# Three of the four products of the split weights in the expert stage

**Profiler page.** The page is one execution under the profiler, slowest core; times in us unless marked ns, Lnnn a source line. Parts: engine busy times, 40 slices in busy tenths (PEclk is TensorE's granted clock), DMA queues, the critical chain, the costliest instruction groups (busy, mean ns, idle before and its releaser), DMA issues. The chain is left out here.

```text
span 2667.0 us, 41733 instructions
## 1 busy us (share of the span) xinstructions
PE 2371.5 (89%) x15164; PEld 2130.3 (80%) x15164; DVE 1512.0 (57%) x2607; ACT 1276.4 (48%) x2902; POOL 502.6 (19%) x489
## 2 busy tenths in 40 slices
PE   7989898999999999999998989898999585599995
PEld 6878888888888888888887979797888453599995
DVE  5464655555554646464646464646465468477775
ACT  2364645455554546463636363636464331344542
POOL 2001111020202020202010101010101155344443
PEclk9999999999999999999999999999999897799998
DMA  5111101010101010101020101010110330466663
GB/s 193 34 22 38 31 28 35 24 36 23 43 17 43 16 51 9 51 9 51 9 58 3 56 5 54 8 51 13 46 34 17 100 122 1 152 207 217 222 200 120
DMA packets 105586, 163.38 MB, mean 61 GB/s; under 512 B 24640, under 2 KB 35392, under 8 KB 105296
## 3 DMA queue, kind: packets, MB, share of 16 engines
q1 hardware_dynamic: 101328, 149.82, 18.4%
q0 software_dynamic: 4096, 11.02, 1.4%
HBM read 145.02 MB, written 15.79 MB: 60 GB/s over the span
## 5 line engine op out<-in xcount | busy, mean ns | idle before, releaser
L626 DVE TENSOR_TENSOR k<-s_ps,k 64x512 fp32r<-64x512 f32 (+1 forms) x384 | 273.3, 712 | 449.2 <-ACT k L552 443.1
L419 PE MATMUL s_ps<-cT_hi,wkv_lo 128*128 128x256 f32 (+1 forms) x1536 | 452.3, 294 | 30.4 <-issue 30.4
L417 PE MATMUL s_ps<-cT_hi,wkv_hi 128*128 128x256 f32 (+1 forms) x1536 | 459.9, 299 | 8.6 <-DVE cT_lo L621 8.6
L552 ACT ACTIVATE k<-s_ps 64x512 fp32r<-64x512 f32 (+1 forms) x384 | 235.0, 612 | 484.1 <-PE s_ps L419 479.4
L418 PE MATMUL s_ps<-cT_lo,wkv_hi 128*128 128x256 f32 (+1 forms) x1536 | 452.1, 294 | 0.0
L417 PEld LDWEIGHTS s_ps<-cT_hi,wkv_hi 128*128 128x128 f32 x1536 | 302.0, 197 | 47.1 <-issue 31.7
L417 PE MATMUL ve_ps<-wkv_hi,cT_hi 128*128 128x512 f32 (+1 forms) x832 | 336.6, 405 | 0.0
L653 DVE TENSOR_TENSOR v<-ve_ps,v 128x512 fp32r<-128x512 f32 (+1 forms) x208 | 143.8, 691 | 334.1 <-ACT v L589 334.1
L358 POOL TENSOR_TENSOR o<-q 128x64 f32<-128x64 f32 x128 | 40.8, 319 | 1524.3 <-ACT q L569 1524.3
L418 PE MATMUL ve_ps<-wkv_lo,cT_hi 128*128 128x512 f32 (+1 forms) x832 | 327.8, 394 | 0.0
L419 PE MATMUL ve_ps<-wkv_hi,cT_lo 128*128 128x512 f32 (+1 forms) x832 | 327.3, 393 | 0.0
(11 more groups left out here) (201 smaller groups left out, 4475.6 us busy)
## 6 DMA issues: line engine op xcount, KB each, us to landing
w<-in_L_ffn_W_dram SPq DMA_DIRECT2D x64, 1024.0 KB, 5.4
ring<-in_ctx_dram SPq DMA_DIRECT2D x96, 512.0 KB, 6.5
q<-q_dram POOLq DMA_DIRECT2D x64, 64.0 KB, 3.1
o_dram<-o SPq DMA_DIRECT2D x64, 64.0 KB, 1.7
ob<-o_dram SPq DMA_DIRECT2D x16, 256.0 KB, 3.0
disp<-zeros SPq DMA_DIRECT2D x1, 2560.0 KB, 16.8
xin<-disp SPq DMA_DIRECT2D x8, 320.0 KB, 5.9
eout<-y POOLq DMA_DIRECT2D x8, 320.0 KB, 3.2
```

The source lines that it names most:

```text
L417: pe.matmul(out, w_hi, m_hi, start=first, stop=False)
L419: return pe.matmul(out, w_lo, m_hi, start=False, stop=last)
L552: act.activation(k_at(c, half, sub, 0), k_view(c, half, sub), ACT.Copy).then_inc(k_hi_done, 1)
L626: dve.tensor_tensor(k_at(c, half, sub, 1), k_view(c, half, sub), k_at(c, half, sub, 0).bitcast(F32), ALU.subtract).then_inc(k_lo_done, 1)
```

**Starting point.**

- time, median of 3 runs: 2666.92 us (2664.37 to 2668.29)
- span of the profiled execution: 2667.0 us
- mean granted TensorE clock over the span: 0.961
- PE busy over the span: 2371.5 us (89%)
- DVE / ACT / POOL busy over the span: 1512.0 / 1276.4 / 502.6 us
- the expert stage: about 2293 us to the end
- an expert, 2440 to 2482 us: PE busy 39.35 of 42.00 us, DVE 31.24, ACT 21.22, POOL 19.20; granted clock 1.00; DMA 215 GB/s

**Computes.**

```python
cap = int(CAP_FACTOR * B * S / E)            # 1.25 * 1024 / 8 = 160
...
ein = disp.reshape(E, cap, D)
h = jax.nn.relu(jnp.einsum('ecd,edf->ecf', ein, W1))
eout = jnp.einsum('ecf,efd->ecd', h, W2).reshape(E * cap, D)
```

**Change tried.** The low part of each weight block is multiplied with the 160 columns of the high part of the tokens (or of the hidden values) alone, and adds to the first half of the PSUM result. The high part of the weights still multiplies all 320 columns. The number of matmuls and of weight loads stays, and so does everything on the other engines; the product of the two low parts is no longer in the result.

```diff
@@ up: the tokens, W1
                     for c in range(DC):
                         tokens = xe[:, c, bass.ds(e, 1), :, :].rearrange("p a s t -> p (a s t)")
+                        high = xe[:, c, bass.ds(e, 1), 0, :].rearrange("p a t -> p (a t)")
                         w = (slice(None), q % 2, c, slice(f * P, (f + 1) * P))
                         pe.matmul(hp[f % 2][:, 0:2 * CAP], w1_hi[w], tokens, start=(c == 0), stop=False)
-                        mm = pe.matmul(hp[f % 2][:, 0:2 * CAP], w1_lo[w], tokens, start=False, stop=(c == DC - 1))
+                        mm = pe.matmul(hp[f % 2][:, 0:CAP], w1_lo[w], high, start=False, stop=(c == DC - 1))
                     mm.then_inc(h_done, 1)
@@ down: the hidden values, W2
                         h = h2[:, q % 2, f, :, :].rearrange("p s t -> p (s t)")
                         a, z = q == 0 and f == 0, q == PIECES - 1 and f == FC - 1
                         pe.matmul(yp[c][:, 0:2 * CAP], w2_hi[w], h, start=a, stop=False)
-                        mm = pe.matmul(yp[c][:, 0:2 * CAP], w2_lo[w], h, start=False, stop=z)
+                        mm = pe.matmul(yp[c][:, 0:CAP], w2_lo[w], h2[:, q % 2, f, 0, :], start=False, stop=z)
```

**Forecast.** Two expert steps were bound by a 10.8 us chain on other engines plus one step's 9.4 us of matmuls. Saving 15.4 us over 16 pairs and about 1 us in the last steps took 16 us off 2667: 2651 us, range 2632 to 2661.

**After the run.** The kernel needs nearly the same time, 0.26% more.

The changed kernel takes 2673.28 us, the median of 20 runs (2665.62 to 2679.87), against 2665.26 us for the kernel before in 20 runs beside them (2656.3 to 2669.34). The ratio of the two is given as 1.0026 with a 95% interval of 1.0018 to 1.0035, so it is slower by 0.26%; the medians lie 8.0 us apart. The prediction was 2651 us.

What follows compares the result with a forecast made beforehand.

Steps and rivals of the forecast that it cites:

- The step that failed: Expert stage: two steps cost the 10.8 us chain plus one step's 9.4 us of matmuls, 20.2 us.
- three other outcomes: Whole kernel: 2630 us if weight loads don't bound, 2659 if the chain reaches further, 2673 if the chain grows; slower 0.03.
- The chain that ends the wait: Expert stage, from the end of `down` through ScalarE, GpSimd and VectorE's W1 low part: 10.8 us, which no matmul shortens.
- The cost of a narrow matmul: 32 low matmuls a step: 117 ns each instead of 147, held by a 107 ns weight load; 0.96 us less a step.
- Half of the gain reaches the end: Expert stage: one step's 0.96 us counts per two steps, 16 pairs, 15.4 us in all.
- The way to a slower kernel: Expert stage: VectorE's W1 low part overlaps GpSimd's start, chain grows up to 1.3 us in 16 pairs, 2673 us; slower 0.03.

**Why the prediction was wrong.**

**The main cause.** The change shortened TensorE's work by 1.2 us a step, but TensorE waits in every second step for a chain on the other engines that doesn't get shorter: ScalarE and GpSimd make the parts of the next weights, then VectorE makes the low part of W1. The wait grew from 1.1 and 1.5 us to 2.2 and 2.7 us. With nearly every wait of that length the granted clock went to half, 1.2 GHz, for 3.4 or 6.8 us, 61 us in all in the expert stage from 2310 us on, where it had been at 2.4 GHz throughout. With the waits of the changed kernel filled by matmuls that nobody reads, the clock stayed at 1.00 from 2318 to 2603 us, and the kernel took 2647.5 us instead of 2673.3 us. The same matmuls added to the kernel before changed nothing (ratio 1.0). So the falls of the clock cost about 26 us, more than the 18 to 19 us that the shorter matmuls gave.

The changed kernel shows it by itself too. A pair of steps from one wait of 2.2 us to the next took 19.34 us (2363.14 to 2382.48 us) and 19.37 us (2537.28 to 2556.65 us) where the clock held behind the wait, and 20.95 us (2450.15 to 2471.10 us) where it fell.

The Trainium skill, page "TensorE: Matmul & The Clock Gate", section "HAM oscillation — how this bites in real kernels", describes a loop in which each wait between groups of matmuls, of about 3 to 5 us there, lets the clock fall, so that every next group starts cold. The trace agrees in kind, at shorter waits: 2450.15 to 2453.80 us after a wait of 2.23 us stood at 0.55, 2471.10 to 2477.88 us after one of 2.71 us at 0.51.

**The step that failed.** The prediction said that two steps cost the chain of 10.8 us plus one step's matmuls, at the duration that matmuls have at full clock. It took the growth of the wait as free idle time, at a price of nothing, and none of the three other outcomes that it priced had the clock in it. What the runs showed in its place is a price of 1.6 us for a fall of 3.4 us and 3.1 us for one of 6.8 us, some 26 us in the kernel. The rest of the sum held only while the clock did.

**What half clock does to the loop.** An expert is two times TensorE's matmuls from the end of a wait to the end of the next `down`, and two times the chain from there to the end of the next wait, beside which TensorE runs another step. In the changed kernel the expert from 2450.15 to 2494.50 us took 10.07 and 12.52 us for the matmuls and 10.88 us twice for the chain, 44.35 us in all. With the waits filled, the one from 2445.41 to 2485.04 us took 8.48 and 9.41 us for the matmuls and 10.87 us twice for the chain, 39.63 us in all. So the whole difference of 4.7 us lies in the matmuls that ran at half clock, where a pair took 480 instead of 257 ns. The chain that ends the wait is as long as it was, as the prediction held.

**The cost of a narrow matmul: right in kind, a little too high.** The prediction took 117 ns for the matmul of 160 columns, since a weight load of 128 columns has to hide behind it, and not 74 ns, the half of 147. Only the pair can be read, 257 ns, which leaves 110 ns if the wide one is unchanged. So a step lost 1.2 us, not 0.96 us. The Trainium skill, same page, section "LDWEIGHTS (loading the stationary operand)", gives the columns divided by 1.2 as the nanoseconds of a load, 107 ns for 128 columns by that page. The trace agrees with that rule: loads of 65 and 128 columns differed by 53 ns. That it is the load that holds the narrow matmul at 110 ns fits these numbers, and the pair shrank by 37 ns where half of a matmul's columns would have been 73 ns; but no run changed the load alone, so this isn't shown.

**Half of the gain reaches the end: right at full clock.** The prediction said that of what the matmuls lose in two steps, one step's share reaches the end, in 16 pairs of steps. 16 times 1.2 us is 19 us. With the waits filled the kernel was 18.8 us faster than the kernel before (2647.5 against 2666.2 us in the runs beside them), and an expert took 39.6 us instead of 42.15 us. With only `down` or only `up` changed an expert took 40.9 us wherever the clock held.

**The way to a slower kernel named the right time for the wrong reason.** The prediction gave 2673 us for it, from VectorE's W1 low part coming over GpSimd's start, each delaying the other by up to 1.3 us a pair. That the kernel took just this time is luck. The overlap did come: GpSimd's W2 low part took 5.06 us there instead of 4.65 us. But it comes in the chain that TensorE mostly doesn't wait for: the chains that ended the waits of 2.2 to 2.7 us took 10.7 to 10.8 us, as before. With the waits filled GpSimd still took 5.08 us at the overlap, in a kernel 26 us faster, and TensorE's wait behind it was 0.3 us. So that overlap costs some 0.3 us a pair at most, and what made the kernel slower is the clock.

**The length of the wait, not the width of the matmuls.** With the matmuls of the kernel before and 1.2 us more work on VectorE ahead of the wait's end, the clock fell behind all 12 waits of 1.9 us and more in the later experts, an expert took 47.8 us and the kernel 2707.2 us. The longer chain alone was estimated to give about 2686 us, and an expert that ran at full clock in that kernel took 44.7 us. What stays open is what decides at waits of 1.7 to 2.1 us, with half of the change: there the clock fell behind some of them and not behind others of equal length, in the whole stage three times with `down` alone changed and six times with `up` alone, the first wait of about 3 us among them. A single wait of 2.44 us in the kernel before, ending at 2318.60 us, left the clock at 1.00, and the one of 2.43 us at the same place in that kernel with matmuls added, ending at 2316.90 us, had 3.4 us at half clock with it. So the length of one wait isn't all that counts.

**What to carry to other kernels.**

Before taking work off TensorE in a loop where it already waits for another engine, add what is taken off to that wait and look at how long waits have to be in that kernel before the granted clock falls; a wait isn't free if the matmuls behind it run at half clock. Shorten the chain that ends last first, or keep TensorE busy through the wait: here 20 useless matmuls an expert turned a loss of 8 us into a gain of 19 us. And where each matmul loads new weights of 128 columns, don't expect half the columns to take half the time.

**What the hardware showed that was not expected.**

- In the kernel before, the regular waits of 1.1 and 1.5 us never cost the clock in the expert stage. In the changed one those of 2.2 to 2.7 us did 11 times out of 13, and with half of the change, at 1.7 to 2.1 us, both were seen. A growth of about 1 us in a wait was worth 26 us in the kernel.
- At half clock a pair of a 320-column and a 160-column matmul took 480 ns instead of 257 ns.
- VectorE's first low part of the hidden values, 0.31 us by itself, took 2.85 us in the kernel before, at 2449.27 us, while GpSimd's subtraction ran, and ended just after it. The Trainium skill, page "GPSIMD Engine Reference", section "1. Specifications", names contention over the SBUF interfaces that GpSimd shares with VectorE, for VectorE's instructions with two SBUF inputs; the trace fits that here, with 2.5 us on one instruction.
